# Attention with maxima and value products placed by tables, across groups and batches

## What was changed

The cost formulas of `schedule` go. Each item that TensorE runs takes its slot from the tuple `PLACES[body][group]`; steps of VectorE alone take the slot of the item before them. Each unit's value products take their slot from `VALUES_AT[body][group][unit]`; a number of 48 or more lies in the next group, also when that is in the next batch. What is due after the last slot of all is run at the end. ScalarE's copy of a group's second half of outputs follows into the next batch. The place of the sigmoid is written out.

```diff
+        SIGMOID_IN = dict(middle=(2, 9), last=(1, 9))
+        PLACES = dict(
...
+            middle=(
+                (2, 5, 6, 10, 10, 14, 18, 18, 20, 20, 22, 24, 26, 28, 29, 30, 30, 32, 34, 34, 35, 35, 38, 39, 40, 40, 43, 43, 43, 46, 46, 47, 47),
+                (3, 5, 8, 9, 12, 13, 16, 18, 21, 24, 25, 26, 27, 28, 29, 30, 31, 34, 35, 36, 36, 37, 40, 42, 45),
+                (0, 3, 3, 4, 6, 7, 9, 10, 14, 17, 20, 22, 24, 25, 27, 29, 30, 32, 34, 37, 38, 39, 40, 42, 45, 46),
+                (1, 2, 2, 4, 6, 7, 9, 11, 14, 17, 20, 22, 25, 25, 29, 30, 33, 37, 37, 40, 42, 43, 47, 47)),
...
+        VALUES_AT = dict(
...
+            middle=(
+                (11, 15, 19, 19, 25, 29, 39, 43, 46, 46, 50, 55),
+                (11, 15, 22, 22, 25, 27, 30, 34, 36, 51, 55, 55),
+                (11, 18, 23, 23, 25, 35, 39, 39, 44, 49, 54, 54),
+                (10, 19, 23, 23, 28, 28, 34, 40, 46, 51, 55, 55)),
...
+        def schedule(body, prep, post, last):
...
-                cost = [item_cost(g, m, kind, k, prep) for m, (kind, _, k) in enumerate(seq)]
-                early = 0.82 if last and g == NG - 2 else 1.0
-                pace = early * (sum(SLOT_COST) + sum(c[1] for c in cost)) / max(1, sum(c[0] for c in cost))
-                slots, clock, m = [], 0, 0
-                for i in range(NU * HG):
-                    clock += SLOT_COST[i]
-                    while m < len(seq) and (sum(c[0] for c in cost[:m]) * pace <= clock + LEAD or i == NU * HG - 1):
-                        clock += cost[m][1]
-                        slots.append(i)
-                        m += 1
+                places, slots = list(PLACES[body][g]), []
+                for kind, _, k in seq:
+                    slots.append(places.pop(0) if kind != "D" else slots[-1] if slots else 0)
...
-                        if u == LAG - 1 and g:
-                            evacuate(b, g - 1, 1)
+                        if u == LAG - 1 and b * NG + g:
+                            before = b * NG + g - 1
+                            evacuate(before // NG, before % NG, 1)
                 if body == "last":
                     begin_tiles()
-                evacuate(b, NG - 1, 1)
+                    evacuate(b, NG - 1, 1)
...
+            due = {}
+            for gi in range(B * NG):
+                body = "first" if gi < NG else "middle" if gi < (B - 1) * NG else "last"
+                for u in range(NU):
+                    due.setdefault(gi * NU * HG + VALUES_AT[body][gi % NG][u], []).append((gi // NG, gi % NG, u))
...
-                        trail.append((g, u))
-                        if len(trail) > LAG:
-                            products(b, *trail.pop(0))
-                for g, u in trail:
-                    products(b, g, u)
+                            for unit in due.pop(gi * NU * HG + n, ()):
+                                products(*unit)
```

## The computation

```python
h = layernorm(x) * (1 + ca) + sa
Q, K, V = heads(h, Wq, bq), heads(h, Wk, bk), heads(h, Wv, bv)
scores = Q @ K.T / sqrt(8) + lam * (tanh(Q) @ J) @ tanh(K).T
probs = softmax(where(causal, -inf, scores))
x = x + ga * ((probs @ V) @ Wo.T + bo)
h = layernorm(x) * (1 + cb) + sb
e = argmax(h @ centroids.T)              # one expert for each token
x = x + gb * (alpha * expert[e](h) + (1 - alpha) * h)
```

## The kernel as it stood

| what | number |
|---|---|
| timed runs | 764.19, 765.58, 767.05 us |
| span of the profiled execution (its own time) | 763.0 us |
| TensorE (PE) busy | 676.8 us, 89% |
| VectorE (DVE) busy | 542.5 us, 71% |
| ScalarE (ACT) busy | 500.7 us, 66% |
| chain that ended last | PE 53%, DVE 17%, ACT 11%, DMA 6%, issue 6% |

### Its profile

One profiled execution on the slowest core, in us unless ns is written; L12 is line 12 of the kernel. 1 busy time (PEld: TensorE's weight loads), 2 busy tenths in 40 slices (PEclk: granted clock), 3 DMA queues, 4 the chain that ended last, 5 costly groups with the idle time before them and its releaser, 6 DMA issues.

```text
span 763.0 us, 15337 instructions
## 1 busy us (share of the span) xinstructions
PE 676.8 (89%) x5199; PEld 341.9 (45%) x5199; DVE 542.5 (71%) x1248; ACT 500.7 (66%) x1182; POOL 257.0 (34%) x340
## 2 busy tenths in 40 slices
PE   3668899999999998999999989999998989898793
PEld 2244334333333433444334434343443325888793
DVE  6969766887866787777667878778877802797553
ACT  1422577766768876667877676867576788666572
POOL 2006609200201843513129334120261300456643
PEclk9956899999999999999999999999999999999997
DMA  8377542333321250614304324326131463532510
GB/s 223 138 241 258 201 138 70 127 108 105 119 64 64 71 180 10 202 34 162 119 18 132 120 86 128 115 102 168 38 103 44 169 206 107 164 100 77 157 35 11
DMA packets 56213, 89.88 MB, mean 118 GB/s; under 512 B 11025, under 2 KB 26925, under 8 KB 55880
## 3 DMA queue, kind: packets, MB, share of 16 engines
q1 hardware_dynamic: 50484, 79.01, 33.2%
q0 software_dynamic: 3392, 7.90, 2.9%
q10 hardware_dynamic: 2260, 2.00, 0.9%
HBM read 50.07 MB, written 36.86 MB: 114 GB/s over the span
## 4 chain that ended last, share of the span: by engine, by line
PE 53%; DVE 17%; ACT 11%; DMA 6%; issue 6%; SPq 3%; ACTq 1%; POOL 1%; DVEq 0%; POOLq 0%
PE PS L1259 15%; PE PS L1219 12%; PE PS L1285 11%; ACT arenaA L1041 7%; DVE PS L1704 5%; PE PS L1347 3%; DVE block_max L1711 3%; PE PS L1336 3%; ACT arenaB L958 2%; PE PS L1289 2%; SPq L395 2%; DVE arenaB L1382 2%; PE PS L1224 1%; DMA arenaB<-r_den 1%; DVE arenaA L1382 1%
## 5 line engine op out<-in xcount | busy, mean ns | idle before, releaser
L1041 ACT ACTIVATE arenaA<-PS 128x512 f32<-128x512 f32 (+3 forms) x768 | 332.3, 497 | 142.8 <-PE PS L1289 97.1
L1704 DVE CUSTOM_DVE_ANT_0 PS<-PS,mask 128x1024 f32<-128x1024 f32 (+3 forms) x256 | 261.4, 1035 | 87.9 <-PE PS L1219 84.8
L1285 PE MATMUL PS<-arenaA 99*128 99x512 bf16 (+3 forms) x768 | 221.3, 332 | 14.6 <-ACT arenaA L1041 11.6
L1219 PE MATMUL PS<-arenaA 96*128 96x512 bf16 (+3 forms) x768 | 200.1, 337 | 19.8 <-DVE block_max L1711 7.9
L1285 PEld LDWEIGHTS PS<-arenaA 99*128 99x128 bf16 x768 | 71.5, 97 | 202.1 <-ACT arenaA L1041 143.1
L1259 PE MATMUL PS<-arenaA,Vs 128*9 128x512 f32 (+3 forms) x1536 | 158.3, 488 | 0.0
L1711 DVE TENSOR_REDUCE block_max<-PS 128x8 f32<-128x1024 f32 (+1 forms) x96 | 100.3, 1045 | 29.6 <-PE PS L1224 27.8
L1219 PEld LDWEIGHTS PS<-arenaA 96*128 96x128 bf16 x768 | 66.9, 100 | 84.8 <-DVE maxima L1704 28.2
L1289 PE MATMUL PS<-after,identb 128*128 128x128 bf16 x512 | 104.3, 221 | 0.0
L857 POOL DMA_INDIRECT out_dram<-arenaA x46 | 46.8, 1018 | 79.6 <-DVE arenaA L1382 76.7
L1090 ACT ACTIVATE arenaA<-PS,b1p 128x128 f32<-128x128 f32 x184 | 53.0, 375 | 26.1 <-PE PS L1336 26.0
(11 more groups left out here) (220 smaller groups left out, 686.9 us busy)
## 6 DMA issues: line engine op xcount, KB each, us to landing
arenaA<-k_parts SPq DMA_DIRECT2D x96, 128.0 KB, 2.7
arenaA<-q_parts SPq DMA_DIRECT2D x93, 128.0 KB, 2.6
o_raw<-OT SPq DMA_DIRECT2D x32, 256.0 KB, 2.0
arenaA<-by_expert SPq DMA_DIRECT2D x31, 192.5 KB, 3.1
q_parts<-arenaB SPq DMA_DIRECT2D x18, 256.0 KB, 3.4
k_parts<-arenaB SPq DMA_DIRECT2D x18, 256.0 KB, 4.3
arenaA<-in_L_ffn_W_dram SPq DMA_DIRECT2D x2, 2048.0 KB, 10.7
w_turned<-arenaA SPq DMA_DIRECT2D x2, 2048.0 KB, 6.9
```

The source lines that it names most:

```text
L1041: a.activation(PT[:, u % EB, h, off:HALF], PS[:, 4 + n % SB_, off:HALF], ACT.Exp).then_inc(exp_ok, 1)
L1219: last = mm(PS[:, place + c0 // HALF, at:at + c1 - c0], SQ(g, h)[0:KROWS, t * P:(t + 1) * P], SK(g, h)[0:KROWS, c0:c1], start=(at == 0), s ...
L1285: last = mm(bank[:, off:HALF], SK(g, h)[0:MROWS, kb * P:(kb + 1) * P], SQ(g, h)[0:MROWS, qc * HALF + off:(qc + 1) * HALF], start=True, sto ...
L1704: v.tensor_tensor_reduce(out=src, in0=src, in1=mask[:, S - n:S], scale=1.0, scalar=-3e38, op0=ALU.add, op1=ALU.max, accum_out=maxima[:, pl ...
```

## Forecast, written ahead of the run

The prediction took TensorE as the nearly full engine in attention, with only its idle time and hidden weight-load waits recoverable. Its terms, -8.8 - 2 + 1.8 = -9 us, gave 756.5 us, range 744 to 767.

## On the chip

New time over old: 0.9549, so faster.

The changed kernel took 731.95 us (median of 4 runs, 730.44 to 734.12) against 766.32 us for the kernel before (4 runs, 764.19 to 767.15): a ratio of 0.9549, 95% interval 0.9512 to 0.9586, so 34.4 us less. The profiled execution has a span of 728.7 us.

A forecast was written before the change was run, and what follows sets the result against it.

The forecast's parts named there:

- Only idle time of TensorE can be taken back: In the four attention batches, the change can recover only TensorE's 31.5 us idle plus busy time really spent awaiting weight loads.
- Of 21.9 us of waits for exponentials and maxima, 40% would go: In attention, TensorE's waits of 8.8 us for exponentials and 7.1 + 6.0 us for maxima would shrink by 8.8 us.
- Value products never stand ahead of the scores that need the same exponentials: In the tables, value products never come before scores already needing the same exponentials, so they add no wait.
- Running the value products across the batch ends gives 2 us: At three batch ends, carrying products into the next batch saves perhaps 0.7 us each, 2 us in all.
- Products bunched at one place cost 1.8 us: In some attention groups, bunched value products leave ScalarE without a score, costing 1.8 us.
- The strongest rival: Paired products delay the next score 0.5 us beyond ScalarE's banks in 16 groups: 773 us; slower by over 0.5% given 0.13.

## Review

### Why the prediction was wrong

It had the direction right and missed the size: about 9 us were forecast, 34.4 us were gained (766.32 to 731.95 us).

The main cause of the gain is that in the new order TensorE waits much less for its two partners, ScalarE (exponentials) and VectorE (row maxima): some 28 of the 34.4 us, as estimated below. This needs both tables at once. With only the items (chunks, projections and the like, which TensorE runs between the scores) placed by their table the kernel took 770.94 us, with the value products' table alone 768.62 us, and with both 731.95 us. The shares were shown by relieving one partner in either order. With exponentials halved, the old order fell by 17.0 us to 748.79 and the new one by only 4.2 us to 727.74; with VectorE reading a quarter of each chunk (a score product made for its row maxima), the old one fell by 17.5 us to 748.25 and the new one by 10.2 us to 721.79. So of the 34 us, about 13 were waiting on exponentials and about 7 to 8 waiting on maxima, as far as this relief reaches; the halved exponentials still left waits. About 6 us more come from value products of several units (a unit's are eight products) that stand directly behind each other: the kernel before had 8 such units behind another, the changed one has 37, and taking those 37 apart made it 738.89 us, 7 us more.

The traces let the whole gain be accounted for, as an estimate. Each of TensorE's products in attention is counted from its start to the start of the next, and split into the short interval that is common for a product of this kind and size followed by that kind (the 20th percentile over all profiles, for rare ones the shortest; value products that stand together count as one), and what goes beyond it, which is waiting in the main:

| kernel | attention, us | short intervals | beyond them | of this ahead of scores | ahead of chunks |
|---|---|---|---|---|---|
| before | 553.8 | 487.8 | 66.0 | 29.2 | 24.4 |
| items' table alone | 563.7 | 488.6 | 75.1 | 26.0 | 29.5 |
| value products' table alone | 556.8 | 483.2 | 73.7 | 27.3 | 31.0 |
| both (after) | 519.4 | 481.0 | 38.4 | 9.6 | 13.8 |
| both, units taken apart | 527.7 | 488.8 | 38.9 | 9.6 | 16.9 |

Waits fell by about 28 us, and turning less often between kinds of product took away about 7 us. Of the 28 us of waits only some 17 stood in the profile as idle time of TensorE in attention; the other 11 were inside its busy time. Either table alone made the waits longer. Why the two orders fit each other only together, no run shows slot by slot.

Step by step:

- *Only idle time of TensorE can be taken back, 31.5 us in attention, and what of its busy time is really a wait.* The step that failed is that the sum put nothing for the second part. Over the whole span recorded busy time fell by 20.5 us (676.8 to 656.3) with the same 5,199 matmuls, and in attention by 17.6 us, about half of what was gained there: some 11 us of waits that the profile calls busy, and 7 us of turns between kinds of product. That busy time holds waits was shown by halving the exponentials in the old order: TensorE's busy time in attention fell from 521.55 to 515.27 us with its own work unchanged. The weight loads ahead of the scores point the same way, as they waited 118.6 us for exponentials between 60 and 580 us in the kernel before and 90.5 us in the changed one, but they do not measure the loss: in the two slower kernels with one table each they waited 104.9 and 100.9 us. The Trainium skill, Perfetto Trace Analysis, "Identifying the Most-Contended Engine", says that the busy share of matmuls is not a good measure of how near a kernel is to its limit; the 20.5 us of busy time that went away here without a matmul going agree.
- *Of 21.9 us of waits for exponentials and maxima, 40% would go, 8.8 us.* The share was too small: the scores' waits fell from 8.8 to 0.2 us and the chunks' from 13.1 to 5.3 us, together by 16.4 us or three quarters. Two other waits on VectorE grew from 1.3 and 1.2 to 5.3 and 4.6 us, so that 9.0 us are left; that this stands near the forecast is luck. The step also treated the two tables as if each took away waits of its own. They do not: with the items alone, scores waited 4.8 us, but chunks waited 14.3 us for maxima and the two other waits on VectorE came to 8.7 us.
- *Value products never stand ahead of the scores that need the same exponentials, so they add no wait.* Six of the 192 units do stand there, one to three slots too early. It cost little: beyond their short intervals, TensorE's starts of value products came 0.3 us late in all before and 2.1 us after.
- *Running the value products across the batch ends gives 2 us.* Alone it gave nothing: 767.09 us, ratio 1.0019 with an interval from 1.0003 to 1.0034. ScalarE's pause at the end of the second batch was 2.66 us before and still 2.36 us in that run; with both tables it was 1.27 us.
- *Products bunched at one place cost 1.8 us.* The sign was wrong. The 36 places with two or three units save about 7 us against the same order with them apart; the prediction saw only what a long stretch of value products does to ScalarE, not what TensorE saves by turning less often.
- *The strongest rival: bunched value products hold up the scores and so ScalarE, and the time is 773 us.* It did not come with both tables. That value products should keep away from slots in which TensorE also runs an item was not the point either: with 85 of 86 such units moved to free slots and the items left in place, the kernel took 763.93 us.

### What to carry to other kernels

When one engine feeds two others in a fixed order, place all of its work together: a better order of one kind of work against an old order of the rest can be slower, and a test of each part alone then hides the gain of the whole. Do not take recorded busy time of TensorE as the floor; relieve each partner in turn (half of the exponentials, a quarter of the maxima) and see how much the kernel gains, since that prices the waits better than the idle column does. Join matrix products of one kind where the partners' buffers allow it, and check the waits that this brings: with the value products' table alone the same 36 joined places saved turns, and the kernel was still slower, at 768.62 us.

### What the runs showed of the hardware

A run of value products costs less when two units stand directly behind each other. These are lines of TensorE's timeline of the changed kernel with its joined units taken apart (738.89 us), with a unit of 256 columns and one of 128 columns (L1273), scores (L1304, with L1308 for the masked part) and a chunk (L1233):

```profile
215.37 0.22 PE L1308 MATMUL PS<-after,identb 128*128 128x128 bf16 x1
215.52 0.62 PE L1273 MATMUL PS<-arenaA,Vs 128*9 128x256 f32 x8
216.07 0.34 PE L1304 MATMUL PS<-arenaA 99*128 99x384 bf16 x1
216.24 0.22 PE L1308 MATMUL PS<-after,identb 128*128 128x128 bf16 x1
216.30 0.33 PE L1233 MATMUL PS<-arenaA 96*128 96x384 bf16 x1
...
217.62 0.41 PE L1273 MATMUL PS<-arenaA,Vs 128*9 128x128 f32 x8
217.95 0.28 PE L1304 MATMUL PS<-arenaA 99*128 99x256 bf16 x1
```

The two joined, in the changed kernel (x16; the first unit has 256 columns, the second 128):

```profile
220.44 0.84 PE L1273 MATMUL PS<-arenaA,Vs 128*9 128x256 f32 x16
221.21 0.39 PE L1304 MATMUL PS<-arenaA 99*128 99x512 bf16 x1
```

From the first value product to the next score it is 0.55 us (216.07 - 215.52) and 0.33 us apart, 0.88 us in all, but 0.77 us joined: 0.11 us less, and over all joined units of the two traces 0.12 us less for each, whatever their columns. The way into a unit costs too: after the same 128-column product (L1308) the next start is 0.15 us later when it is a value product (215.52 - 215.37) and 0.06 us later when it is a chunk (216.30 - 216.24), 0.09 us more. A turn there and back is 0.21 us. For the 37 units that stand behind another in the changed kernel that is about 8 us, and taking them apart cost 7 us by the medians and 8 by the ratios. The kernel before had eight such units, at its batch ends, so the change saved 29 turns, about 6 us.

A value product fills 9 columns of the array for one head, with four heads side by side, while a score uses the whole width. The Trainium skill, TensorEngine Tiling (Array Packing), "Key Properties", says that a change of tiling mode drains TensorE; the 0.21 us would fit it, if the four heads side by side count as such a mode, which no run here shows. The two kinds of product also differ in their data type (float32 and bfloat16), and no run here tells which of the two makes the turn dear.
